# Scores of the last 20 keys in two matmuls instead of three, in a decoder block with split fp32 products

### Which function is being tuned?

```python
hidden_states = jnp.concatenate([context, latents], axis=1)          # 1500 + 56 = 1556 keys
q = (latents @ Wq).reshape(b, q_len, 4, 8, 128)                       # 4 kv heads x 8 query heads
k = (hidden_states @ Wk).reshape(b, kv_len, 4, 128)
v = (hidden_states @ Wv).reshape(b, kv_len, 4, 128)
scores = jnp.einsum('bqhgd,bkhd->bhgqk', q, k) * scale
attn = jax.nn.softmax(scores.astype(jnp.float32), axis=-1).astype(q.dtype)
out = jnp.einsum('bhgqk,bkhd->bqhgd', attn, v)
return out.reshape(b, q_len, 32 * 128) @ Wo
```

### Which lines change?

The last chunk's keys get a tile of their own, `k_tail`, with 84 columns per head: the low part in columns 0 to 19, the high part in 32 to 51, zeros elsewhere. ScalarE and VectorE write these 20 columns in extra instructions when they split the last group of keys. For the last chunk's scores TensorE multiplies columns 0 to 51 by the high queries and columns 32 to 83 by the low queries into 52 rows of one bank, so rows 0 to 19 hold low x high plus high x low, and rows 32 to 51 hold high x high. ScalarE copies rows 0 to 19 out as before; VectorE adds rows 32 to 51 to that copy in a new instruction, and the last maximum then reads the sum in place of PSUM. TensorE starts with 88 empty instructions in place of 44.

```diff
--- before.py
+++ after.py
@@ -500,7 +500,7 @@
                                             vx[:, u % 2, s % 2].rearrange("p h v -> p (h v)"), start=True, stop=True)
                 last.then_inc(o_ps, 1)
 
-            blanks(pe, 44, m.sem("pe_blanks"))
+            blanks(pe, 88, m.sem("pe_blanks"))
             pe.wait_ge(id_in, 16)
             turn_x(0)
             pe.wait_ge(early_in, 16 * 5)
     with ExitStack() as stack:
         m = Space(nc, stack, "ca")
         idn = m.sb("ident", [P, P])
@@ -825,6 +827,7 @@
         qlo = m.sb("q_lo", [P, 2, NQ], F32R)
         khi = m.sb("k_hi", [P, 2, KEYS], F32R)
         klo = m.sb("k_lo", [P, 2, KEYS], F32R)
+        ktail = m.sb("k_tail", [P, 2, 3 * TAIL_ROWS], F32R)
         vhi = m.sb("v_hi", [P, NCH - 1, WC], F32R)
         vlo = m.sb("v_lo", [P, NCH - 1, WC], F32R)
         vtail = m.sb("v_tail", [P, D], F32R)
@@ -849,6 +852,7 @@
         c_hi, c_lo = m.sem("ctx_hi"), m.sem("ctx_lo")
         q_in = [m.sem(f"q_in{k}") for k in range(2)]
         kv_ps, kv_hi, kv_lo = (m.sem(n) for n in ("kv_ps", "kv_hi", "kv_lo"))
+        tail_hi, tail_lo, t_out, go = (m.sem(n) for n in ("k_tail_hi", "k_tail_lo", "tail_scores_added", "waits_split"))
         s_ps, s_out, max_ok = (m.sem(n) for n in ("scores_ps", "scores_out", "keymax"))
         mt_ps, rmax_ok, mb_ps, sub_ok, exp_ok = (m.sem(n) for n in ("max_turned", "rowmax", "max_wide", "shifted", "exp"))
         hi_ok, lo_ok, sum_ok, pv_ok = (m.sem(n) for n in ("weights_hi", "weights_lo", "keysum", "pv"))
@@ -943,7 +947,7 @@
 
             sp.dma_start(idn[:], ident).then_inc(idn_in, 16)
             queries(0, 0)
-            sp.wait_ge(zero_ok, 2)
+            sp.wait_ge(zero_ok, 3)
             sequences(sp, run)
             widen_inverse(LAST, 0)
             store(LAST, 0)
@@ -983,6 +987,7 @@
                         low_ctx(unit, 2)
 
             blanks(pool, 8, m.sem("pool_blanks"))
+            nc.gpsimd.memset(ktail[:].bitcast(F32), 0.0).then_inc(zero_ok, 1)
             nc.gpsimd.memset(vtail[:].bitcast(F32), 0.0).then_inc(zero_ok, 1)
             nc.gpsimd.memset(ptail[:].bitcast(F32), 0.0).then_inc(zero_ok, 1)
             sequences(pool, run)
@@ -1000,7 +1005,10 @@
                 need(act, kv_ps, unit, KV_BATCH, KV_FROM[j + 1] + n + 1)
                 if j % 2:
                     g, h = n // 2, n % 2
-                    nc.scalar.activation(khi[:, h, group_cols(g)], bank[:, kv_bank(j, n), 0:GW[g]], ACT.Copy).then_inc(kv_hi, 1)
+                    b, s = bank[:, kv_bank(j, n)], slice(g * GROUP, (g + 1) * GROUP)
+                    if g == NG - 1:
+                        nc.scalar.activation(ktail[:, h, TAIL_ROWS:TAIL_ROWS + TAIL], b[:, GROUP:GWMAX], ACT.Copy).then_inc(tail_hi, 1)
+                    nc.scalar.activation(khi[:, h, s], b[:, 0:GROUP], ACT.Copy).then_inc(kv_hi, 1)
                 else:
                     out = vhi[:, 2 * n:2 * n + 2].rearrange("p c d -> p (c d)")
                     nc.scalar.activation(out, bank[:, kv_bank(j, n), 0:2 * WC], ACT.Copy).then_inc(kv_hi, 1)
@@ -1081,9 +1089,9 @@
                 for j in range(NJ):
                     period(unit, j, not (first and j == 0), not (last and j == NJ - 1), last)
 
+            act.wait_ge(zero_ok, 3)
             for n in range(NK):
                 high_kv((-1, 0), NJ - 1, n)
-            act.wait_ge(zero_ok, 2)
             sequences(act, run)
             for p in range(RING, NPAIRS):
                 high_weights(LAST, -1, p)
@@ -1094,8 +1102,11 @@
                 need(dve, kv_hi, unit, KV_BATCH, KV_FROM[j + 1] + n + 1)
                 if j % 2:
                     g, h = n // 2, n % 2
-                    s = group_cols(g)
-                    nc.vector.tensor_tensor(klo[:, h, s], bank[:, kv_bank(j, n), 0:GW[g]], khi[:, h, s].bitcast(F32),
+                    b, s = bank[:, kv_bank(j, n)], slice(g * GROUP, (g + 1) * GROUP)
+                    if g == NG - 1:
+                        nc.vector.tensor_tensor(ktail[:, h, 0:TAIL], b[:, GROUP:GWMAX],
+                                                ktail[:, h, TAIL_ROWS:TAIL_ROWS + TAIL].bitcast(F32), ALU.subtract).then_inc(tail_lo, 1)
+                    nc.vector.tensor_tensor(klo[:, h, s], b[:, 0:GROUP], khi[:, h, s].bitcast(F32),
                                             ALU.subtract).then_inc(kv_lo, 1)
                 else:
                     c = slice(2 * n, 2 * n + 2)
@@ -1106,10 +1117,16 @@
             def key_max(unit, j, c):
                 w = CW[c]
                 need(dve, s_out, unit, CHUNKS, j * NCH + c + 1)
+                scores = bank[0:w, c % NBANK, 0:NQ]
+                if c == NCH - 1:
+                    nc.vector.tensor_tensor(pr[0:w, c], pr[0:w, c], bank[TAIL_ROWS:TAIL_ROWS + w, c % NBANK, 0:NQ],
+                                            ALU.add).then_inc(t_out, 1)
+                    need(dve, t_out, unit, NJ, j + 1)
+                    dve.nop().then_inc(go, 1)
+                    scores = pr[0:w, c]
                 if c > 1:
                     need(dve, max_ok, unit, NJ * NMAX, j * NMAX + c - 1)
-                nc.vector.tensor_tensor(mx[0:w], bank[0:w, c % NBANK, 0:NQ], pr[0:w, 0] if c == 1 else mx[0:w],
-                                        ALU.max).then_inc(max_ok, 1)
+                nc.vector.tensor_tensor(mx[0:w], scores, pr[0:w, 0] if c == 1 else mx[0:w], ALU.max).then_inc(max_ok, 1)
 
             def row_max(unit, j):
                 need(dve, mt_ps, unit, NJ, j + 1)
@@ -1258,8 +1275,15 @@
                     need(pe, max_ok, unit, NJ * NMAX, j * NMAX + c - NBANK)
                 if c % 3 == 0 and c < 3 * NG:
                     need(pe, kv_lo, unit, KV_BATCH, KV_FROM[j - j % 2] + 2 * (c // 3) + j % 2 + 1)
-                mm3(nc, bank[0:w, b, 0:NQ], (khi[:, j % 2, s], klo[:, j % 2, s]), (qhi[:, j % 2], qlo[:, j % 2]),
-                    True, True).then_inc(s_ps, 1)
+                if c == NCH - 1:
+                    both = TAIL_ROWS + TAIL
+                    need(pe, tail_lo, unit, NJ, 2 * (j // 2) + j % 2 + 1)
+                    nc.tensor.matmul(bank[0:both, b, 0:NQ], ktail[:, j % 2, 0:both], qhi[:, j % 2], start=True, stop=False)
+                    nc.tensor.matmul(bank[0:both, b, 0:NQ], ktail[:, j % 2, TAIL_ROWS:TAIL_ROWS + both], qlo[:, j % 2], start=False,
+                                     stop=True).then_inc(s_ps, 1)
+                else:
+                    mm3(nc, bank[0:w, b, 0:NQ], (khi[:, j % 2, s], klo[:, j % 2, s]), (qhi[:, j % 2], qlo[:, j % 2]),
+                        True, True).then_inc(s_ps, 1)
 
             def weighted(unit, j, c):
```

### Where does the old version spend its time?

How to read it: one execution, slowest core, us unless ns; L and a number is a source line. 1 busy time by engine, 2 the same in 40 slices (tenths; PEclk the granted TensorE clock), 3 DMA queues, 4 the chain that set the end, 5 groups by cost and what they waited for, 6 DMA issues and landing times. The chain is left out here.

```text
span 2890.7 us, 50230 instructions
## 1 busy us (share of the span) xinstructions
PE 2779.6 (96%) x16380; PEld 2556.1 (88%) x16380; DVE 2113.1 (73%) x2611; ACT 1684.8 (58%) x2581; POOL 1578.9 (55%) x1161
## 2 busy tenths in 40 slices
PE   8989989999999999999999999999999999987999
PEld 6769989999999999999999999999999999975877
DVE  4632358888888888888888888888888888883344
ACT  2322446666767676766676766666666667662321
POOL 1222325665757575757575757575756657552230
PEclk9989999999999999999999999999999999998999
DMA  2137621212222222212122222121312122114621
GB/s 78 49 112 269 223 74 31 68 41 58 50 52 55 53 50 50 49 50 49 50 49 50 52 53 57 42 75 25 78 31 68 34 64 49 31 23 148 207 79 48
DMA packets 296528, 200.38 MB, mean 69 GB/s; under 512 B 226828, under 2 KB 266348, under 8 KB 295292
## 3 DMA queue, kind: packets, MB, share of 16 engines
q1 hardware_dynamic: 281328, 161.94, 21.5%
q10 hardware_dynamic: 14172, 32.51, 3.0%
q0 software_dynamic: 816, 3.19, 0.3%
HBM read 143.48 MB, written 50.97 MB: 67 GB/s over the span
## 5 line engine op out<-in xcount | busy, mean ns | idle before, releaser
L971 POOL TENSOR_TENSOR ca_keysum<-ca_keysum,ca_weights 128x448 f32<-128x448 f32 (+1 forms) x704 | 1093.6, 1553 | 60.0 <-POOL ca_keysum L971 0.4
L1013 ACT ACTIVATE ca_weights<-ca_bank 128x448 f32<-128x448 f32 (+1 forms) x832 | 449.8, 541 | 261.4 <-PE ca_bank L88 237.8
L1143 DVE TENSOR_TENSOR ca_weights_lo<-ca_weights,ca_weights_hi 128x896 fp32r<-128x896 f32 x384 | 557.7, 1463 | 16.4 <-ACT ca_weights_hi L1031 15.7
L1111 DVE TENSOR_TENSOR ca_keymax<-ca_bank,ca_keymax 128x448 f32<-128x448 f32 (+1 forms) x704 | 437.3, 621 | 91.3 <-ACT ca_weights L1013 69.4
L1122 DVE TENSOR_TENSOR ca_weights<-ca_weights,ca_max_wide 128x1792 f32<-128x1792 f32 (+1 forms) x256 | 419.2, 1658 | 77.4 <-PE ca_max_wide L1291 77.4
L968 POOL TENSOR_TENSOR ca_keysum<-ca_weights 128x448 f32<-128x448 f32 x64 | 74.3, 1161 | 708.2 <-ACT ca_weights L1019 708.2
L86 PE MATMUL ca_bank<-split_w_hi,split_ctx_hi 128*128 128x256 f32 x1536 | 440.9, 287 | 4.1 <-DVE ca_keymax L1111 1.8
L88 PE MATMUL ca_bank<-split_w_hi,split_ctx_lo 128*128 128x256 f32 x1536 | 431.2, 281 | 0.0
L87 PE MATMUL ca_bank<-split_w_lo,split_ctx_hi 128*128 128x256 f32 x1536 | 430.1, 280 | 0.0
L1031 ACT ACTIVATE ca_weights_hi<-ca_weights 128x896 fp32r<-128x896 f32 x384 | 364.1, 948 | 59.0 <-PE ca_out L88 31.2
L1019 ACT ACTIVATE ca_weights<-ca_weights 128x1792 f32<-128x1792 f32 (+1 forms) x256 | 355.2, 1414 | 74.1 <-DVE ca_weights L1122 74.0
(11 more groups left out here) (177 smaller groups left out, 5262.4 us busy)
## 6 DMA issues: line engine op xcount, KB each, us to landing
split_ctx_raw<-ctx SPq DMA_DIRECT2D x45, 768.0 KB, 5.0
q<-qp_q_stage_hi ACTq DMA_DIRECT2D x32, 448.0 KB, 2.5
q<-qp_q_stage_lo ACTq DMA_DIRECT2D x32, 448.0 KB, 2.7
ca_q_hi<-q SPq DMA_DIRECT2D x64, 224.0 KB, 3.2
ca_q_lo<-q SPq DMA_DIRECT2D x64, 224.0 KB, 3.5
ca_inv_wide<-inv SPq DMA_DIRECT2D x64, 224.0 KB, 3.6
oT<-ca_out_stage SPq DMA_DIRECT2D x64, 224.0 KB, 2.8
oe_o_raw<-oT SPq DMA_DIRECT2D x32, 448.0 KB, 3.4
```

The lines of the kernel that those rows point to most:

```text
L971: nc.gpsimd.tensor_tensor(su[0:w], su[0:w], pr[0:w, c], ALU.add).then_inc(sum_ok, 1)
L1013: nc.scalar.activation(pr[0:w, c], bank[0:w, c % NBANK, 0:NQ], ACT.Copy).then_inc(s_out, 1)
L1111: nc.vector.tensor_tensor(mx[0:w], bank[0:w, c % NBANK, 0:NQ], pr[0:w, 0] if c == 1 else mx[0:w], ALU.max).then_inc(max_ok, 1)
L1143: nc.vector.tensor_tensor(ptl[:, s], pr[:, c:c + 2], pth[:, s].bitcast(F32), ALU.subtract).then_inc(lo_ok, 1)
```

### What were the times without the change?

| | |
|---|---|
| device time, median of 3 (lowest to highest) | 2883.69 us (2882.39 to 2890.45) |
| profiled execution: time / span | 2892.47 us / 2890.7 us |
| TensorE matmul busy | 2779.6 us, 96% |
| VectorE busy | 2113.1 us, 73% |
| ScalarE busy | 1684.8 us, 58% |
| GpSimd busy | 1578.9 us, 55% |
| mean granted TensorE clock | 0.986 |
| TensorE busy from 500 to 2500 us | 1971.5 us of 2000 |

### What did the forecast say?

TensorE, nearly always busy in the cross attention, sets the time. Stalls from the add sum to 34 us; open layout effects and some absorption make it 32 us: 2916 us, 8 times in 10 between 2897 and 2933.

### What happened to the run time?

Run time went up by 3.3%.

| | before | after |
|---|---|---|
| device time, median of 4 (lowest to highest) | 2883.79 us (2882.39 to 2890.45) | 2979.77 us (2976.54 to 2988.19) |
| ratio, 95% interval | | 1.0333 (1.0305 to 1.036) |
| profiled execution: time / span | 2892.47 / 2890.7 us | 2982.06 / 2980.3 us |
| mean granted TensorE clock | 0.986 | 0.978 |

The account below looks back on a forecast made before the run.

Parts of the forecast that it names:

- What counts is when TensorE goes on at the end of the scores: Cross attention, end of each of the 64 score stages: the change acts there, so TensorE's moment of going on sets its effect.
- The removed 0.20 us is lost where a bank is awaited: Score stages followed by values: the saved pass (0.20 us, 13 us over 64 stages) only lengthens TensorE's idle time there.
- The small extra splits of the tail keys: Two of ScalarE and two of VectorE each second stage, ahead of work with some room: counted as nothing.
- The add costs 34 us in series: VectorE's add before the last maximum delays TensorE 0.67 us in 32 stages and 0.40 us in 32: 34 us.
- The last maximum ends 0.70 us later: End of VectorE's back-to-back maxima in each score stage: the add with its semaphore delays the last one by 0.70 us.
- Row maximum, shift and exponentials move along and add nothing: After the last maximum of each score stage: these steps shift along with TensorE, at no further cost.

### Why was the prediction right in direction and a third of the size?

**The main cause.** Forecast were 32 us more, measured were 96. The change left the last maximum of every period with two inputs in SBUF, and in 14 of 64 periods it then took 3.7 to 4.3 us instead of 0.61 us, waiting for GpSimd's subtracts on the context. With that maximum reading PSUM, and nothing else changed, the kernel fell from 3.33% above before to 1.40%: 56 of the 96 us. With GpSimd's third group of subtracts held back until the maximum was done it fell to 1.03%, with the SBUF inputs in place. Both halves, the two SBUF inputs and the subtracts, are thus shown. Of the rest, 36 us are the new add in series ahead of the maximum, and 4 us remain with both taken away. Why the maximum loses so often is shown as far as this: each of ScalarE's splits of the context releases one subtract, and with these splits begun 0.06 us ahead of the maximum instead of 1.30 us, none of 15 maxima was long. In the kernel before, with nothing changed but the maximum reading SBUF, they begin 0.27 us ahead of it; that cost only 0.15%, and the maximum was long once in 15. With an idle add ahead of it too they begin 0.98 us ahead, and 2 of 15 were long. The last 0.32 us came with the rest of the change, two matmuls and the tail tile; which of these is not shown.

The Trainium skill, "SBUF — State Buffer", section "Who interferes with whom", says that a VectorE instruction with two SBUF inputs contends with a GpSimd instruction that reads SBUF. Its section "Summary: rules for kernel authors" says that the second one to issue is then blocked until the first finishes. The trace agrees on who contends: the add beside the subtracts, with one input in PSUM, took 0.61 us, the maximum with two inputs in SBUF 3.73. It differs on the length: one subtract takes 1.0 us, and the maximum of 3.73 us was passed over by three more after the one running.

**"What counts is when TensorE goes on at the end of the scores": right.** TensorE's turning of the running maximum, its first work that needs the last maximum, waited once before and 64 times after, 95.7 us in sum.

**"The removed 0.20 us is lost where a bank is awaited": right.** That wait, in the stages followed by values, grew from 19.0 to 24.9 us. The remaining 7 us or so of the 13 stand against something the sum had left out: 44 more empty instructions at TensorE's start, beside which its first turning of tokens waited 14.4 us instead of 7.7, and 7.6 again with 44 of them. The times of these two kernels are too close to settle these 7 us. The small extra splits of the tail keys, which the prediction counted as nothing, are at most a few us: with the add and the SBUF input taken off the chain the kernel, splits and all, was 4 us above before.

**"The add costs 34 us in series": right.** With the add moved behind a maximum that reads PSUM the kernel was 0.14% above before, with the add ahead of that maximum 1.40%: 1.26 points, 36 us. The 64 waits of the turning products came to 33.5 us with the add ahead. An idle add put into the kernel before, with the maximum reading SBUF, gave 1.25%. The parts of this term were off a little and made up for each other: from the start of the add to that of the maximum VectorE took 0.85 us (0.61 for the add, 0.23 idle), not 0.70, and the products waited some 0.5 to 0.6 us in the stages followed by values, not 0.67, and 0.45 in those followed by keys, not 0.40.

**"The last maximum ends 0.70 us later": the step that failed.** It took the maximum's duration, 0.67 us from start to start, as unchanged while the change moved one of its inputs from PSUM to SBUF. In three periods of four that was so (0.61 us). In the fourth it took 3.7 to 4.3 us in 14 of 16 sequences, as it waited for GpSimd's subtracts, and this step mis-sized the term by 45 us of stall (95.7 us of waiting against 50.4 with the PSUM input).

**"Row maximum, shift and exponentials move along and add nothing": wrong behind the long stalls.** TensorE came back from 3.57 us of standing still at a granted clock of 0.50, the 1.2 GHz level, and from turning the maximum to widening the result it took 3.92 us instead of 2.54. Over all periods this way was 22 us longer than in the kernel whose maximum reads PSUM. Some of it was given back, as other waits, those filed under "issue", were 16.7 us shorter (19.8 us) with the long stalls than without them (36.5). So 45 + 22 - 17 = 50 us by the trace stand beside 56 us by the ratios and 53 us by the spans of the two profiled executions.

**What stays open.** The release of the subtracts ahead of the maximum is not the whole rule. One maximum in the kernel after won with the same early release (1.01 us, beginning 0.50 us ahead of the next subtract, where others lost at 0.36 to 0.46), and in the kernel before with an SBUF maximum nine won against a subtract released some 14 us earlier. Nor does the distance to the next subtract decide it: in the kernel after with 44 empty instructions two maxima won that began 0.35 us ahead of the next subtract, while others lost at 0.51. By what order the two engines are served stays open.

### What carries over to other kernels?

When a change moves an operand of a VectorE instruction from PSUM to SBUF, look at what GpSimd runs at that moment: the instruction's own duration is no longer that of the old rows. Here the maximum needed no summed scores at all, since it only shifts the exponentials; it could have taken the high x high rows from PSUM at once, with the add behind it, and the price falls from 3.3% to 0.14%. And a matmul saved just ahead of a wait gained nothing here: count the saved time only where TensorE doesn't wait for another engine next.

### What did the runs show of the hardware?

A VectorE instruction with two SBUF inputs that waits beside GpSimd is not always served when the running GpSimd instruction ends. In 14 periods of the kernel after it waited through three or four further subtracts of 1.0 us; the profile books this as the VectorE instruction's own duration (3.73 us), not as idle time, so the waits view names VectorE's maximum and nothing points to GpSimd. The tell is a spread within one form: 611 ns at the least, 614 in the median and 4326 at most in the kernel after:

```profile
L1129 DVE TENSOR_TENSOR ca_keymax<-ca_weights,ca_keymax x64: 611/614/4326, 409.9 to 2671.7; 20x448 f32<-20x448 f32 x64
```

44 more empty instructions at TensorE's start, each counting up a semaphore, stood beside 6.7 us of longer wait, 0.15 us each.
